# Two one-hot blocks in five instead of one in three in the max aggregation of a graph kernel

**Profile.** One profiled execution on the slowest core, in us unless ns is written; L12 is line 12 of the kernel. 1 busy time (PEld: TensorE's weight loads), 2 busy tenths in 40 slices (PEclk: granted clock), 3 DMA queues, 4 the chain that ended last, 5 costly groups with the idle time before them and its releaser, 6 DMA issues.

```text
span 889.6 us, 13820 instructions
## 1 busy us (share of the span) xinstructions
PE 725.7 (82%) x5097; PEld 518.4 (58%) x5097; DVE 464.4 (52%) x1104; ACT 166.7 (19%) x371; POOL 224.8 (25%) x237
## 2 busy tenths in 40 slices
PE   2466887998999858999987888766868899998882
PEld 1354586887898637999944656533424355554441
DVE  7435878847558472311135366698487633332223
ACT  0310231322400012333310022111100022221110
POOL 4000000000000000433301777777010234443210
PEclk9997979999999966999999899988988999999995
DMA  3350110000000045899826456565329399999962
GB/s 106 94 174 1 36 60 1 1 1 1 1 2 2 1 166 177 276 326 312 269 96 241 111 150 174 153 188 162 97 84 371 114 310 403 403 403 402 404 260 88
DMA packets 82273, 147.32 MB, mean 166 GB/s; under 512 B 10413, under 2 KB 54989, under 8 KB 82195
## 3 DMA queue, kind: packets, MB, share of 16 engines
q1 hardware_dynamic: 67622, 115.08, 36.2%
q0 software_dynamic: 11408, 28.34, 11.0%
q10 hardware_dynamic: 3165, 2.88, 0.9%
HBM read 128.25 MB, written 21.47 MB: 168 GB/s over the span
## 4 chain that ended last, share of the span: by engine, by line
PE 56%; DVE 19%; DMA 9%; issue 3%; SPq 2%; POOL 1%; ACT 1%; DVEq 1%; POOLq 0%; ACTq 0%
PE ps L1249 6%; PE ps L1263 5%; PE ps L1046 5%; PE ps L1542 5%; PE ps L1410 5%; PE ps L1565 4%; PE ps L1073 4%; PE ps L901 4%; DVE arena L1819 3%; DVE arena L2609 3%; DMA rows<-in_L_ffn_W_dram 2%; DMA arena<-in_L_ffn_W_dram 2%; PE ps L1019 2%; PE ps L1075 2%; DVE ya L1819 2%
## 5 line engine op out<-in xcount | busy, mean ns | idle before, releaser
L739 POOL DMA_INDIRECT big<-xn_rows,spots x46 | 45.4, 987 | 405.1 <-DVE spots L2234 372.0
L1073 PE MATMUL ps<-big 125*128 125x144 bf16 x825 | 90.6, 237 | 12.7 <-issue 6.5
L1819 DVE TENSOR_TENSOR arena<-arena,ps 125x400 f32 x110 | 58.0, 527 | 79.3 <-PE ps L1075 66.4
L1073 PEld LDWEIGHTS ps<-big 125*128 125x128 bf16 x825 | 81.6, 104 | 17.9 <-DVE big L1819 8.7
L1075 PE MATMUL ps<-big 125*128 125x64 bf16 x825 | 88.5, 201 | 1.8 <-issue 1.8
L1075 PEld LDWEIGHTS ps<-big 125*128 125x128 bf16 x825 | 79.7, 103 | 7.8 <-issue 4.9
L1819 DVE TENSOR_TENSOR big<-ps,b1cols 128x512 f32<-128x512 f32 x32 | 22.1, 692 | 108.3 <-PE ps L1551 108.3
L2609 DVE TENSOR_TENSOR_SCAN arena<-arena,ps 128x512 f32<-128x512 bf16 (+1 forms) x41 | 51.6, 1259 | 40.3 <-PE ps L1428 31.3
L1410 PE MATMUL ps<-arena,kept 125*128 125x512 bf16 (+1 forms) x225 | 56.3, 410 | 17.4 <-DVE arena L2609 16.1
L857 PE MATMUL ps<-zerob 128*128 128x512 bf16 x267 | 68.5, 412 | 0.9 <-DVE big L2365 0.9
L803 POOL DMA_INDIRECT mixw<-btab,srcs x56 | 55.4, 990 | 48.0 <-DMA btab<-yb 31.2
(11 more groups left out here) (393 smaller groups left out, 1191.4 us busy)
## 6 DMA issues: line engine op xcount, KB each, us to landing
arena<-in_L_ffn_W_dram SPq DMA_DIRECT2D x64, 1024.0 KB, 13.3
arena<-in_L_ffn_W_dram POOLq DMA_DIRECT2D x12, 1024.0 KB, 6.7
rtab<-arena SPq DMA_DIRECT2D x40, 256.0 KB, 3.6
arena<-new_node SPq DMA_DIRECT2D x40, 128.0 KB, 3.1
rows<-in_L_ffn_W_dram SPq DMA_DIRECT2D x4, 1024.0 KB
mixw<-in_L_ffn_W_dram SPq DMA_DIRECT2D x4, 1024.0 KB, 20.9
turned<-in_L_ffn_W_dram SPq DMA_DIRECT2D x4, 1024.0 KB, 19.7
kept<-in_L_ffn_W_dram SPq DMA_DIRECT2D x4, 1024.0 KB, 19.9
```

Source lines behind the costliest of these rows:

```text
L1073: pe.matmul(psflat[:, at:at + K2 * WIN], ohs[:, s, u, t * TP:t * TP + 128], pieces[:, 0:K2 * WIN], start=first and t % 2 == 0, stop=False, ...
L1819: return v.tensor_tensor(out, p, q, op)
```

**Old kernel.**

| what | us |
|---|---|
| median of 3 runs | 893.28 (889.51 to 894.78) |
| the profiled execution, its time | 891.35 |
| its span | 889.6 |
| TensorE matmul busy | 725.7 |
| VectorE busy | 464.4 |
| GpSimd busy | 224.8 |
| ScalarE busy | 166.7 |

**Computes.**

```python
xn = _layernorm(x)                               # x: 625 nodes x 256
x = x + L0_gnn(xn) + L0_mix(xn)
x = x + L0_ffn(_layernorm(x))                    # 8 experts, top 2
xn = _layernorm(x)
x = x + L1_gnn(xn) + L1_mix(xn)
x = x + L1_ffn(_layernorm(x))                    # 64 experts, top 2
# in L1_gnn, over 20625 edges (src, dst), dst sorted, each node once with itself:
bases = node @ W_bases                           # 625 x 128
comb = node @ W_comb + b_comb
msg = bases[src]
agg_sym = segment_sum(msg * sym_w[:, None], dst)
agg_sum = segment_sum(msg, dst)
agg_max = segment_max(msg, dst)                  # the part that the change touches
```

**Change tried.** Two module-level lists say which blocks are made in which way, and two conditions say after which block the next set of one-hot columns is made and its source numbers are loaded. Before, `MATCHED` is 0, 3, 6, ..., 39 and 40. After, it is 0, 2, 5, 7, 10, 12, ..., 35, then 36 and 40; a set of columns, that is two blocks, is made every five blocks and no longer every six. `NSET` goes from 8 to 9.

```diff
--- before.py
+++ after.py
@@ -57,7 +57,7 @@
 BIG = 2.0 ** 120
 MB = 512
 NMB = -(-E // MB)
-MATCHED = [b for b in range(NMB) if b % 3 == 0 or b == NMB - 1]
+MATCHED = [b for b in range(NMB - 5) if b % 5 in (0, 2)] + [NMB - 5, NMB - 1]
 GATHERED = [b for b in range(NMB) if b not in MATCHED]
 NSET = -(-len(MATCHED) // 2)
 EPS = 1e-5
@@ -658,9 +658,9 @@
                                      turned_runs[0:n, b % 2, k * DB:(k + 1) * DB]).then_inc(runs_stored[b % 2], 16)
 
                 for b in range(NMB):
-                    if b % 6 == 0 and b // 6 + 2 < NSET:
-                        sp.wait_ge(onehot_ready, b // 6 + 1)
-                        load_sources(b // 6 + 2)
+                    if b % 5 == 0 and b // 5 + 2 < NSET:
+                        sp.wait_ge(onehot_ready, b // 5 + 1)
+                        load_sources(b // 5 + 2)
                     if b + 4 < NMB:
                         sp.wait_ge(run_step, b + 1)
                         load_flags(b + 4)
@@ -2612,8 +2612,8 @@
 
                 for b in range(NMB):
                     running_max(b)
-                    if b and b % 6 == 0 and b // 6 + 1 < NSET:
-                        one_hot(b // 6 + 1)
+                    if b and b % 5 == 0 and b // 5 + 1 < NSET:
+                        one_hot(b // 5 + 1)
                     if b == 0:
                         neighbour_sums(0)
                         neighbour_sums(1)
```

**Estimate beforehand.** TensorE and VectorE handing each other every block bound the stage from 478 to 636 us. Products +6.0, transposes -0.4, columns +1.4 and block 2 -0.8 gave about +6, taken as +5: 898.5 us, range 891.5 to 904.5.

**After the run.** The edit cost 1.2% of the run time.

| what | us |
|---|---|
| median after, 4 runs | 903.91 (899.93 to 906.93) |
| median before beside it, 4 runs | 892.58 (889.51 to 894.78) |
| ratio, with its 95% interval | 1.0123 (1.0084 to 1.0162) |
| the profiled execution after, its time and its span | 903.82 and 902.2 |
| TensorE, VectorE, GpSimd busy | 733.4, 467.1, 216.5 |

A forecast was written before the change was run, and what follows sets the result against it.

The forecast's parts named there:

- the gathers are not the bound: Stage from 478 to 636 us: TensorE waited for gathered rows only 5.5 us in all, at the first two gathered blocks.
- GpSimd's two blocks less: GpSimd's gathering in the stage: two blocks less of it lie off the path, so no time was counted for them.
- two more one-hot blocks cost 3.0 us each: TensorE's one-hot products in the stage: 42 us on the chain over 14 full blocks; two more add 6.0 us.
- one more set of columns costs 1.4 us: VectorE's making of one-hot rows: one more full set, about 2 us of work, 1.4 us more on the chain.
- block 2 gives back 0.8 us: Start of the stage: block 2 no longer waits for its rows, which gives back 0.8 us.
- a clock that stays up: TensorE late in the stage: some six one-hot blocks at 3.4 instead of 4.9 us, 9 us less; faster by over 0.5%: 0.13.
- the overlap: TensorE in the stage: some new products may fill time already spent waiting for VectorE, so +5 us taken, not +6.

**Why the prediction was right in direction and half in size.**

**The cause.** The kernel became 11 us slower (7.5 to 14.5) chiefly because one-hot blocks now stand in the wrong places among the steps of the attention part, which lie between the first 13 blocks, and not because there are more of them. Every block ends in a scan on VectorE, in order; scan 7 is here the scan of block 7. The changed lists make blocks 5 and 7 by one-hot products where they were 6 and 9, and have a set of columns made ahead of the copy of the queries. Blocks 5 and 7 delay the very scans behind which VectorE takes up the queries and the keys of the attention, and leave TensorE only gathered blocks of 0.6 us to do while it waits for them: it waited 3.41 us for the queries, where it had not waited, and 5.19 us, where it had waited 2.43 us, around the softmax of the keys. Moving just these two blocks in the kernel before, with nothing added, made it 0.75% slower (interval 0.47 to 1.02%), and the stretch from the start of scan 4 to the start of scan 13 went from 36.3 to 42.2 us, with a wait of 1.43 us for the queries and of 5.19 us around the softmax; in the changed kernel it is 45.5 us. About 2 of these 5.9 us are the clock's: the same 175 matmuls were busy 33.7 us at a mean granted clock of 0.92, where they had been busy 31.7 us at 1.00. Moving them back in the changed kernel brought it from 1.0123 to 1.0049 times the time before, and with the first 13 blocks as before and all the extra products later it took 0.9988 times (0.9959 to 1.0017). The rest of the 9.2 us between scans 4 and 13 is, as the traces read, the one extra one-hot block there, 10, and the columns ahead of the queries; with only that set of columns made behind the copy of the queries, TensorE's wait for them was 1.43 us instead of 3.41 and the stretch 1.6 us shorter.

**That the gathers are not the bound: right.** The forecast said that GpSimd's two blocks less lie off the path. After the change GpSimd waits 18.1 us for free buffers (9.5 and 8.6 us in its two groups), where it had waited 0.6 us, and nothing became faster.

**That two more one-hot blocks cost 3.0 us each: this step failed.** The forecast saw the stage as TensorE and VectorE handing each other blocks, with no term for the attention's steps between them, so the two waits above are nowhere in its sum. It took the products' share of the chain, 42 us, and divided it by 14 blocks. An average over a stage says nothing of the next block: two blocks more behind block 12 cost nothing that can be measured, the one more among the first 13 at most about 2.3 us, while two blocks that were only moved cost 6 us. For the 2.3 us: the piece from the start of the values' products to scan 13, which has one block more, took 17.0 us where it was 14.7 (557.33 - 540.35 and 543.00 - 528.31); a part of that is the clock, at 0.92 in this piece where it had been 1.00. In the whole chain the products even went down, from 42 to 39 us. (The forecast's 3.2 us for a one-hot block at full clock is the time to the start of the next instruction; the matmuls themselves took 3.41 us in the trace before.)

**That one more set of columns costs 1.4 us: not as a price either.** The set that is one more in all cost nothing late in the stage. What added 2.0 us to a wait is that the third set is made after block 5 and so ahead of the queries. The diff shows it: `b % 6` became `b % 5`, and `queries()` follows at `b == 5`. The forecast read the number of sets and not the neighbours of the line.

**That block 2 gives back 0.8 us: did not come through.** Block 2 no longer waits 0.78 us for its rows, but scan 4 starts 28.1 us after the first product against 28.2 us. Its own products take 3.6 us, and block 3 became cheaper in turn.

**Why the late half costs nothing that can be measured.** With the first 13 blocks made as before, and two one-hot blocks and a set of columns more behind them, the kernel took 889.2 us against 890.9 us before. After block 23 VectorE weighs between the scans and has the more to do. The windows of the two kernels that cover about the same blocks (us, then busy us and instructions of TensorE, its weight loads, VectorE, ScalarE and GpSimd, the granted clock, the DMA share and GB/s), first before, from scan 4 to the values' products, then up to scan 13, then late:

```profile
506.70:528.00 21.30, 18.20 (x92) 11.83 (x91) 12.65 (x18) 5.47 (x10) 16.12 (x18) 1.00 0.55 145
528.00:543.00 15.00, 13.49 (x85) 10.33 (x84) 9.65 (x16) 3.11 (x6) 11.34 (x13) 1.00 0.68 185
...
583.50:627.00 43.50, 30.63 (x140) 16.34 (x140) 36.06 (x34) 7.26 (x13) 29.77 (x27) 0.80 0.57 159
```

and after:

```profile
511.90:540.00 28.10, 18.84 (x93) 12.19 (x92) 12.90 (x18) 5.61 (x10) 19.66 (x21) 0.93 0.44 117
540.00:557.30 17.30, 16.64 (x91) 11.90 (x90) 9.50 (x15) 2.35 (x4) 6.30 (x7) 0.92 0.51 139
...
598.00:641.00 43.00, 31.92 (x156) 17.80 (x155) 38.10 (x41) 7.62 (x13) 27.50 (x25) 0.84 0.59 157
```

Late, VectorE is busy 36.1 of 43.5 us and then 38.1 of 43.0 us. TensorE is busy 30.6 and 31.9 us, and its extra products go, as these rows read, into time in which it waited for a scan. The forecast took 1 us off its sum, since "some of the new products may fill time in which TensorE already waits"; late that fits all of them, while early the waits themselves grew. The Trainium skill, in "Perfetto Trace Analysis" under "Optimization Strategy", says that a kernel can have several regimes with different engines most contended, and that interleaving them may help. The trace agrees with the first: in the early piece TensorE is the busier of the two (18.8 of 28.1 us, VectorE 12.9), late it is VectorE (38.1 of 43.0 us, TensorE 31.9). No run here interleaves them.

**The rival, a clock that stays up: not decisive, and early it went the other way.** It said that denser products keep TensorE at its full clock and end the kernel near 890 us. Late this came true in part: the granted clock was 0.84 where it had been 0.80, and of the full one-hot blocks that start in the stretch that is 583.50 to 627.00 us before, four took 4.90 to 6.16 us, while of the five in 587 to 625 us after, four took 3.4 us and one 6.35. Yet the last piece, from scan 13 on, was as long as before (92.6 and 93.0 us). What a better clock gives there can be read from the profiles of four kernels that make the same later blocks: the piece took 92.6 to 93.1 us in three of them, at a mean granted clock of 0.88, and 89.9 us in one, at 0.94. That is about 3 us, where the forecast had 9.

Early the clock fell. Before, it was 1.00, all of it at 2.4 GHz, from scan 4 to scan 13. After, it was still 1.00 up to 530 us, past the wait of 3.41 us, and 0.84, so a part of it at 1.2 GHz, from 528 to 540 us, where the wait of 5.19 us lies; the values' products behind it took 5.74 us where they had taken 4.74 (with a gap of 0.3 between two parts). The Trainium skill, in "TensorE: Matmul & The Clock Gate", Part 1, says that the clock is gated by how busy the array has been and halves when it idles. The trace agrees at the longer wait, with 0.84 around it.

The forecast of +5 us (a sum of +6, less 1 for the overlap) stands against a measured +11 (7.5 to 14.5). It comes from a price per block that no run bears out. That the size came within reach was luck, and so in the main was the direction: what was overcounted late stood against what was missed early. Of the 11 us, 8.7 us lie inside the stage, from the first one-hot product to the end of the last scan, of the profiled executions; whether the rest is the change's or the spread of the runs stays open.

**What to carry to other kernels.**

When a stream of blocks is threaded through other work at fixed block numbers, the kind of each block is part of the schedule: a long block belongs where TensorE would wait for another engine's step, and not just ahead of the scan that starts that step. Before such a list is changed, write down for each fixed piece which block stands ahead of its trigger and which during its wait. And where two things end a wait at nearly the same time, taking one away shows the other: look for the last two releasers, not for the last.

**What the runs showed of the hardware.**

In two kernels of this case, nearly equal waits of TensorE ended with a different clock. In the changed kernel the keys' products came after a wait of 3.41 us and took 4.48 us; in the changed kernel with ScalarE's exponentials of the keys placed one block later they came after a wait of 3.54 us and took 6.17 us. In the 12 us ahead of them both had done the same work at a granted clock of 1.00 (busy 8.6 and 8.5 us). Why the two differ stays open. The windows over these products, in the changed kernel and then in the other one (stretch and its us, then busy us and instructions of TensorE, its weight loads, VectorE, ScalarE and GpSimd, the granted clock, the DMA share and GB/s):

```profile
522.00:531.00 9.00, 7.07 (x29) 4.30 (x30) 3.84 (x6) 0.45 (x1) 6.33 (x7) 1.00 0.50 135
```

```profile
519.00:528.00 9.00, 7.56 (x24) 4.76 (x25) 3.35 (x5) 0.00 (x0) 6.00 (x7) 0.81 0.48 137
```

The granted clock was 1.00 in the first and 0.81 in the second, so a part of it at 1.2 GHz. The 15 matmuls of a one-hot block took 3.41 us at a granted clock of 1.00 (at 576.37 us in the changed kernel) and 6.35 us at 0.53 (at 612.00 us).
